# Stage ends reordered and the row maxima transposed on VectorE instead of TensorE in a three-stage transformer block

**Profiler page.** How to read it: one execution, slowest core, us unless ns; L and a number is a source line. 1 busy time by engine, 2 the same in 40 slices (tenths; PEclk the granted TensorE clock), 3 DMA queues, 4 the chain that set the end, 5 groups by cost and what they waited for, 6 DMA issues and landing times. The chain is left out here.

```text
span 839.4 us, 17463 instructions
## 1 busy us (share of the span) xinstructions
PE 769.9 (92%) x5356; PEld 486.7 (58%) x5356; DVE 581.1 (69%) x813; ACT 418.4 (50%) x849; POOL 233.6 (28%) x436
## 2 busy tenths in 40 slices
PE   4799999999896999999999999999998999969997
PEld 2677888888664445444444444444544445548886
DVE  4458646576375688888888887888888774335763
ACT  2434122142012577777777777777766784432121
POOL 3344233342101023112321132113212522036441
PEclk9899999999896699999999999999998999989999
DMA  9735243342774454576447743774468700716711
GB/s 314 215 114 196 84 185 136 137 176 58 221 189 87 56 74 68 70 104 82 65 62 101 93 64 56 96 98 60 67 84 144 183 8 8 163 64 151 196 54 50
DMA packets 66005, 93.01 MB, mean 111 GB/s; under 512 B 26428, under 2 KB 27964, under 8 KB 65644
## 3 DMA queue, kind: packets, MB, share of 16 engines
q1 hardware_dynamic: 65676, 91.70, 51.7%
q10 hardware_dynamic: 288, 0.79, 0.4%
HBM read 56.96 MB, written 34.87 MB: 109 GB/s over the span
## 5 line engine op out<-in xcount | busy, mean ns | idle before, releaser
L1374 ACT ACTIVATE b_probs<-ps 128x512 f32<-128x512 f32 (+2 forms) x640 | 313.5, 559 | 139.9 <-PE ps L1517 135.2
L1093 DVE TENSOR_REDUCE top<-ps 128x2 f32<-128x1024 f32 (+2 forms) x256 | 232.4, 954 | 32.0 <-PE ps L1137 31.2
L1357 POOL TENSOR_SCALAR_AFFINE_SELECT b_probs<-b_probs 128x256 f32<-128x256 f32 x256 | 102.6, 413 | 388.6 <-ACT b_probs L1374 386.1
L1517 PE MATMUL ps<-early_q_pack,early_k_pack 50*128 50x512 f32 (+3 forms) x528 | 154.9, 418 | 2.4 <-ACT b_probs L1374 2.3
L1137 PE MATMUL ps<-early_k_pack,early_q_pack 48*128 48x512 f32 (+3 forms) x440 | 110.3, 381 | 12.8 <-DVE top L1093 12.7
L1533 PE MATMUL ps<-b_probs,v_pack 128*17 128x512 f32 (+3 forms) x1056 | 115.6, 511 | 0.3
L1137 PEld LDWEIGHTS ps<-early_k_pack,early_q_pack 48*128 48x128 f32 x440 | 67.1, 198 | 73.5 <-DVE top L1093 51.1
L1081 DVE TENSOR_REDUCE top<-ps 128x8 f32<-128x1024 f32 x64 | 77.0, 1222 | 40.5 <-PE ps L1152 40.5
L1517 PEld LDWEIGHTS ps<-early_q_pack,early_k_pack 50*128 50x128 f32 x528 | 74.6, 193 | 49.0 <-ACT b_probs L1374 41.6
L1517 PE MATMUL ps<-b_q_pack,b_k_pack 50*128 50x512 f32 (+3 forms) x240 | 69.3, 404 | 1.5 <-DMA b_q_pack<-neg_top 1.0
L609 ACT ACTIVATE a_parts<-ps,a_b_qk 128x512 fp32r<-128x512 f32 x32 | 22.1, 689 | 89.6 <-PE ps L93 46.1
(11 more groups left out here) (176 smaller groups left out, 1189.1 us busy)
## 6 DMA issues: line engine op xcount, KB each, us to landing
early_q_pack<-q_scr SPq DMA_DIRECT2D x66, 128.0 KB, 5.3
q_scr<-a_parts SPq DMA_DIRECT2D x16, 512.0 KB, 2.8
k_scr<-a_parts SPq DMA_DIRECT2D x16, 512.0 KB, 2.8
early_k_pack<-k_scr SPq DMA_DIRECT2D x60, 128.0 KB, 5.8
v_scr<-a_v_tile SPq DMA_DIRECT2D x16, 272.0 KB, 2.1
a_x_in<-x SPq DMA_DIRECT2D x16, 256.0 KB, 2.6
x_scr<-a_x_b SPq DMA_DIRECT2D x16, 256.0 KB, 2.1
o_scr<-o_t SPq DMA_DIRECT2D x128, 32.0 KB
```

The costliest lines, as they stand in the source:

```text
L1093: last = dve.tensor_reduce(kinds(kind, 1, 1)[:, e, :, 0, q], banks[:, :, at:at + w], AX.X, ALU.max)
L1357: pool.affine_select(out=diagonal, in_=diagonal, compare_op=ALU.is_ge, fill=0.0, base=0, pattern=[[0, PAIRS], [1, P]], channel_multiplier= ...
L1374: act.activation(probs[:, s % PBUF, e, pairs[0]:pairs[-1] + 1, 0:w], ps[:, exp_bank(r, j), 0:len(pairs) * w].rearrange("p (r n) -> p r n", ...
L1517: mm = pe.matmul(ps[:, exp_bank(r, j), n * w:(n + 1) * w], k_pack[r][rows_of(e, SROWS), pairs[n], kt * P:(kt + 1) * P], q_pack[r][rows_of( ...
```

**Starting point.**

- time, median of 3 (lowest, highest): 838.05 us (835.38, 840.08)
- profiled execution: its own time, span: 841.36 us, 839.4 us
- granted TensorE clock, mean: 0.963 of full
- PE busy: 769.9 us (92%)
- DVE busy: 581.1 us (69%)
- ACT busy: 418.4 us (50%)
- POOL busy: 233.6 us (28%)

**Task.**

```python
x = x + 0.5 * ffn(layernorm(x))        # x @ kernel + bias + adapters
x = x + attention(layernorm(x))        # 32 heads of 16, causal, softmax(q k^T / 4) v, then @ Wo.T + bo
x = x + 0.5 * ffn(layernorm(x))        # the same weights as above
```

**Change tried.** In stage a the first chunk does its cuts, its adapter products (`b_factors`, `a_factors`) and its loads in another order: only the adapter rows of the first two groups are loaded early, the other six (`b_late`) behind the weights of queries and keys. At the end of stage a the rows of ones and the first maxima go to the queue earlier, the jobs of the ring lie otherwise between the products, and the wait for the last stores moves into stage b. In the attention the ring loses its two turns: DVE negates and cuts the maxima where they lie and transposes them itself, and the rows go through DRAM (`neg_scr`), with a wait on the queue between the two transfers. In the last units of stage b the sums, weights and results of chunk 0 are prepared earlier, and in the last unit also the scaling and cuts of chunk 1; the last store of the attention moves into stage c. The loop over units ends six units before the last instead of three.

```diff
@@ maxima_taker
-    def join(n, c):
+    def join(n, u, c):
+        at = 2 * u + c
         dve.wait_ge(*place_taken[n])
         src = (top[:, 0:2, :], top[:, 2:5, :])[c]
-        dve.tensor_reduce(peak[:, c, :], src.rearrange("p k n -> p n k"), AX.X, ALU.max).then_inc(peak_ok[c].sem, 1)
-
-    def negate(u, c, place):
-        turned = ps[0:HG * CT, 2 * place, 0:P]
+        dve.tensor_reduce(peak[:, c, :], src.rearrange("p k n -> p n k"), AX.X, ALU.max).then_inc(neg_step.sem, 1)
+        dve.wait_ge(*neg_step[3 * at])
+        maxima_of = peak[:, c, :].rearrange("p (e k) -> p e k", e=2)
+        hi, lo = [neg[:, c, :].rearrange("p (e s k) -> p s e k", e=2, s=2)[:, n, :, :] for n in range(2)]
+        dve.tensor_scalar(hi, maxima_of, -1.0, None, ALU.mult).then_inc(neg_step.sem, 1)
+        dve.wait_ge(*neg_step[3 * at + 1])
+        dve.scalar_tensor_tensor(out=lo, in0=maxima_of, scalar=-1.0, in1=hi.bitcast(F32), op0=ALU.mult,
+                                 op1=ALU.subtract).then_inc(neg_step.sem, 1)
+        dve.wait_ge(*neg_step[3 * at + 2])
         dve.wait_ge(*neg_in[c][u - 1])
-        dve.tensor_scalar(neg_top[:, c, 0, :], turned, -1.0, None, ALU.mult).then_inc(neg_hi.sem, 1)
-        dve.wait_ge(*neg_hi[2 * u + c])
-        dve.scalar_tensor_tensor(out=neg_top[:, c, 1, :], in0=turned, scalar=-1.0,
-                                 in1=neg_top[:, c, 0, :].bitcast(F32), op0=ALU.mult,
-                                 op1=ALU.subtract).then_inc(place_taken.sem, 1)
+        dve.transpose(neg_top[:, c, :], neg[:, c, :].bitcast(F32)).then_inc(neg_ok.sem, 1)
...
@@ top_maker
-    def turn(job, n, place, u):
-        c = job[1]
-        place_free(n)
-        pe.wait_ge(*peak_ok[c][u + (1 - c)])
-        pe.transpose(ps[0:HG * CT, 2 * place, 0:P], peak[:, c, :], ident[:, :]).then_inc(place_made.sem, 1)
...
-def neg_rows(sp, r, c, taken, packs, neg_top, neg_in):
-    sp.wait_ge(*taken)
+def neg_rows(sp, u, r, c, tops, packs):
+    neg_top, (_, neg_ok, neg_out, neg_scr), neg_in = tops[2], tops[5], tops[7]
+    sp.wait_ge(*neg_ok[2 * u + c])
+    sp.dma_start(neg_scr[c].rearrange("j b i -> b j i"), neg_top[:, c, :]).then_inc(neg_out.sem, 16)
+    sp.wait_ge(*neg_out[2 * u + c])
     for e in range(2):
-        for part in range(2):
-            at = e * HALF + KROWS + part
-            dst = packs[r][0][at:at + 1, c, :, :].rearrange("a r n -> a (r n)").bitcast(F32)
-            src = neg_top[e * PAIRS * CT:(e + 1) * PAIRS * CT, c, part, :].bitcast(F32)
-            sp.dma_start(dst, src).then_inc(neg_in[c].sem, 16)
+        at = e * HALF + KROWS
+        dst = packs[r][0][at:at + 2, c, :, :].rearrange("a r n -> a (r n)").bitcast(F32)
+        src = neg_scr[c].rearrange("(e a k) b i -> e a (k b i)", e=2, a=2)[e]
+        sp.dma_start(dst, src).then_inc(neg_in[c].sem, 16)
...
@@ the rings
-RING = [("turn", 1)] + LOW + MID + DIAGONAL[0] + FULL[0:2] + [("turn", 0)] + FULL[2:8] + HIGH + DIAGONAL[1]
-FIRST = LOW + MID + FULL[0:2] + DIAGONAL[0] + FULL[2:4] + [("turn", 0)] + FULL[4:8] + HIGH + DIAGONAL[1]
-LAST = [("turn", 1)]
+RING = LOW + MID + DIAGONAL[0] + FULL + HIGH + DIAGONAL[1]
+FIRST = LOW + MID + FULL[0:2] + DIAGONAL[0] + FULL[2:8] + HIGH + DIAGONAL[1]
...
-FIRST_AMID = [(), (), (), (6,), (), (10,), (), (15,)]
-FIRST_BEHIND = [(0, 1), (2, 3), (4, 5), (7,), (8, 9), (11, 12), (13, 14), (16, 17, 18)]
+FIRST_AMID = [{}, {}, {}, {6: (6,)}, {}, {}, {}, {4: (14, 15), 10: (16,)}]
+FIRST_BEHIND = [(0, 1), (2, 3), (4, 5), (7,), (8, 9), (10, 11), (12, 13), (17,)]
...
@@ stage_a, SP: the first chunk's loads, and the end
+            load_shared_b(slice(0, GC), b_loaded)
             load_rows(w_raw[2][:, :, :], wvT, w_loaded[2])
-            for at in (RANK, 3 * RANK):
-                sp.dma_start(b_raw[at:at + RANK, :, :],
-                             lora_bs.unsqueeze(1).to_broadcast([RANK, GROUPS, D])).then_inc(b_loaded.sem, 16)
...
-            for at in (0, 2 * RANK):
-                sp.dma_start(b_raw[at:at + RANK, :, :],
-                             b_scr.rearrange("(r b) d -> r b d", b=GROUPS)).then_inc(b_loaded.sem, 16)
+            load_own_b(slice(0, GC), b_loaded)
+            for dst, src in ((biases[:, 0, :], bv), (biases[:, 1, :], bo)):
+                sp.dma_start(dst, src).then_inc(rows_in.sem, 16)
             load_rows(w_raw[0][:, :, :], wqT, w_loaded[0])
             load_rows(w_raw[1][:, :, :], wkT, w_loaded[1])
+            load_shared_b(slice(GC, GROUPS), b_late)
+            load_own_b(slice(GC, GROUPS), b_late)
...
+                    if last and j in (NI + 1, NI + 2):
+                        ones_rows(sp, j - NI - 1, packs01, ones, ones_in)
+                    if last and j == 2 * NI - 2:
+                        neg_rows(sp, 0, 0, 0, tops, packs01)
...
-                if last:
-                    for u in range(2):
-                        ones_rows(sp, u, packs01, ones, ones_in)
-                    neg_rows(sp, 0, 0, place_taken[FIRST.index(("turn", 0))], packs01, neg_top, neg_in)
...
-            for out in parts_out:
-                sp.wait_ge(*out[NCH * 2 * NI // QKBUF - 1])
...
@@ stage_a, PE: the first chunk
                 if first:
+                    b_factors()
                     turn(i, 1)
-                    b_factors()
                     ffn_base(i, 1)
-                    for n in range(2):
-                        pe.wait_ge(*up_taken[n][0])
+                    a_factors()
                     turn(i, 2)
                     turn(i, 3)
-                    a_factors()
...
@@ stage_b, POOL, ACT and DVE of the last unit
-            scale_chunk(pool, 1, o_in, r_in, o_loaded, o_scaled)
+                    if left == 0 and j in SCALE_AT:
+                        pool.wait_ge(*o_loaded[1])
+                        scale_tile(pool, SCALE_AT[j], o_in, r_in, o_scaled)
...
+                        if j in SECOND_AT:
+                            if SECOND_AT[j] == 0:
+                                act.wait_ge(*c_proj_made[CT - 1])
+                            result_hi(SECOND_AT[j], 1)
...
-                for t in range(CT):
-                    take_ffn(t)
+                take_ffn(0)
+                take_ffn(1)
+                result_lo(0, 1)
+                take_ffn(2)
+                result_lo(1, 1)
+                result_lo(2, 1)
+                result_lo(3, 1)
+                take_ffn(3)
...
@@ stage_c
+            store_results(sp, UNITS - 1, 1, o_scr, s_scr, o_t, o_taken, o_out)
...
-            for t in range(CT):
-                result_hi(0, t)
...
-            for t in range(CT):
-                result_lo(0, t)
```

More of the change, by code:

```diff
@@ L57 @@
 NPACK = 3
+QKBUF = 4
 PLACES = 2
@@ L186, in turn_sums, with store_results, load_results, load_reciprocals @@
     dve.reciprocal(sums[:, :], sums[:, :]).then_inc(s_turned.sem, 1)
-def load_chunk(sp, i, row, half, x1_scr, o_scr, r_scr, o_in, r_in, x1_in, o_loaded, x1_loaded, x1_free=None):
+def store_results(sp, u, c, o_scr, s_scr, o_t, o_taken, o_out):
+    sp.wait_ge(*o_taken[2 * u + c])
+    half = slice(c * CH, (c + 1) * CH)
+    for h in range(HG):
+        sp.dma_start(o_scr[bass.ds(u * HG * HD + h * HD, HD), half],
+                     o_t[32 * h:32 * h + HD, c, :]).then_inc(o_out[c].sem, 16)
+    sp.dma_start(s_scr[bass.ds(u * HG, HG), half], o_t[HD:P:32, c, :]).then_inc(o_out[c].sem, 16)
+def load_results(sp, row, half, o_scr, o_in, o_loaded):
     src = o_scr[bass.ds(row * D, D), bass.ds(half * CH, CH)].rearrange("(c p) n -> p c n", p=P)
     sp.dma_start(o_in[:, :, :], src).then_inc(o_loaded.sem, 16)
+def load_reciprocals(sp, row, half, r_scr, r_in, o_loaded):
     for h in range(P // HD):
@@ L251, in build @@
         peak = sb("peak", [P, 2, HG * CT])
-        neg_top = sb("neg_top", [HG * CT, 2, 2, P], F32R)
+        neg = sb("neg", [P, 2, 2 * HG * CT], F32R)
+        neg_top = sb("neg_top", [P, 2, 2 * HG * CT])
         ones = sb("ones", [2, CH], F32R)
+        with ExitStack() as below:
+            o_in, r_in = [below.enter_context(nc.sbuf_tensor(name, [P, NI, CH], F32)) for name in ("o_in", "r_in")]
+        parts = sb("parts", [P, QKBUF, PARTS, CH], F32R)
+        parts_out = [Events(whole.enter_context(nc.semaphore(f"parts_out{n}")), 16, 1) for n in range(QKBUF)]
         values01 = [sb(f"v_pack{n}", [P, QT, HG * VC]) for n in range(2)]
@@ L266, in build @@
         place_taken = Events(whole.enter_context(nc.semaphore("place_taken")), 1, PLACES)
-        peak_ok = [Events(whole.enter_context(nc.semaphore(f"peak_ok{c}")), 1) for c in range(2)]
-        neg_hi = Events(whole.enter_context(nc.semaphore("neg_hi")), 1)
-        neg_in = [Events(whole.enter_context(nc.semaphore(f"neg_in{c}")), 64, 1) for c in range(2)]
+        neg_step, neg_ok = [Events(whole.enter_context(nc.semaphore(name)), 1) for name in ("neg_step", "neg_ok")]
+        neg_in = [Events(whole.enter_context(nc.semaphore(f"neg_in{c}")), 32, 1) for c in range(2)]
+        neg_out = Events(whole.enter_context(nc.semaphore("neg_out")), 16)
```

(104 more changed lines are left out.)

185 lines of the change are left out of this document (92 added, 93 removed).

**Forecast.** PE was taken to bound the kernel almost everywhere, with DVE close behind, so its idle time and slow clock count. Separate stretches add: 16 + 7 + 6 + 4 = 33 us off 838, so 805 us, range 794 to 820.

**After the run.** The edit saved 3.3% of the run time.

The changed kernel took 817.48 us (median of 4 runs, 808.50 to 821.74), the kernel before, timed beside it, 839.07 us (median of 4). The ratio is 0.9665 with a 95% interval of 0.9561 to 0.9769: faster. The profiled execution took 814.04 us, with a span of 812.3 us against 839.4 before and a mean clock of 0.973 against 0.963.

The account below looks back on a forecast made before the run.

Parts of the forecast that it names:

- The main cause, the maxima turned without PE: Middle of the attention: removing both turns takes back 1.0 to 1.2 us per unit, some 16 us over 15 units.
- First chunk: Stage a, before the adapter product: a 4.5 us wait for transfers, now a quarter of the bytes; 4 us less.
- Begin of the attention: Start of stage b: earlier queue issues save about 3 us of gap, perhaps 4 to 5 of slow clock, together 7.
- End of the attention: Before stage c's first product: scaling and cuts done inside the last unit leave about 1 of 6.2 us; 6 us less.
- The way to a slower kernel: Attention units: maxima through DRAM come too late, holding PE 3 us in each of 15 units, about 866 us; slower 0.02.

**Why the prediction was right, and which of its terms were mis-sized.**

It said 805 us, in 794 to 820, for an expected gain of 33 us; measured were 817.48 us (ratio 0.9665, 0.9561 to 0.9769), and 27 us of span in the profiled pair.

- **The main cause, the maxima turned without PE: right.** 16 us over the units were forecast, from 1.0 to 1.2 us per unit. The traces show a unit at full clock go from 27.48 to 26.34 us, and 16.0 us over 14 periods. With the turns alone put back (transpose on PE, negation from PSUM, four direct transfers), and the rest of the change kept, a unit took 27.48 us again and the kernel 827.70 us, against 841.18 for the kernel before. The turns are 16 of the 27 us of the pair; some 4 us of that vary from one execution to the next with the clock.
- **Why they cost that: the size came out, the reason only in part.** The forecast took PE's waits at face value: it meant to get back the wait for the join (0.51 us a unit) and the wait behind the second turn (0.60 us), together 1.11 us. The first went, but PE met DVE elsewhere: its waits for reductions rose from 17.2 to 21.9 us in the span. PE's idle time in a unit fell by only 0.32 us, from 1.58 to 1.26, and its busy time by 0.82 us. That the sum of the two waits comes so near to 1.14 us is in part luck.
- **What the runs show of it.** A wait for the join of 0.50 us, put back by itself, made a unit 0.63 us longer; two transposes of 0.28 us, put back by themselves, made it only about 0.15 us longer. The first turn was a round trip: PE waited for DVE's join, DVE for PE's transpose and then for PE's next scores, 0.67 us of idle DVE. Now DVE goes from the join through the negation to the next reduction without a gap. What the second turn's place cost could not be set apart: holding PE back at that point in the new order made a wait of 1.63 us where the old turn was followed by 0.60 us. So some 0.35 us of the 1.14 stay without a shown cause.
- **The transpose on VectorE.** The Trainium skill (page "VectorE: DVE Perf Modes", section "The three transpose paths") says that VectorE transposes only blocks of 32 by 32, and TensorE a whole tile but into PSUM. The trace agrees as far as it goes: 0.21 us for 128x32 on DVE, into SBUF, and DVE's work for the negation stayed 0.56 us per turn; the blocks themselves no row shows, but they fit the layout of the scratch tensor through which the rows are put together.
- **First chunk: the size came out, with other terms in it.** 4 us were forecast from the wait for the adapter rows. That wait fell from 4.5 to 0.2 us, and the last chunk's first product of the queries came 4.7 us earlier (3.1 us in another execution with the same instructions). But PE got two new waits of 1.4 and 2.9 us for transposed tiles of the same chunk, and the clock of the first 42 us was 1.00 in place of 0.93.
- **Begin of the attention: both parts mis-sized, 3.9 of 7 us in the profiled pair.** 3 us were to come from the gap and 4 to 5 from a clock that stays up behind it. The gap itself gave 1.7 us (a wait of 5.1 us became 3.3). The whole stretch up to the first product of the attention became 3.0 us shorter (from 4.7 to 7.7 us gained), with a clock of 1.00 in place of 0.89 between 215 and 245 us and a new wait of 2.1 us for DVE among the last products of the keys. The clock behind the gap did not stay up: it was 0.57 in the stretch from 245 to 275 us, against 0.72 before, and from there to the join in the first unit only 0.9 us more were gained. In another execution with the same instructions up to stage c, and the same waits of 2.1 and 3.3 us, that join came 13.2 us earlier than before and not 8.6. So the size of this term changes from one execution to the next, from 3.9 to about 10 us, and what decides it no run shows.
- **End of the attention: right about the gap, wrong about what follows.** 6 us were forecast from doing the scaling and the cuts inside the last unit. The wait of 6.2 us ahead of stage c became 1.3 us, and the first product of stage c came 30.5 us earlier. But DVE now waits 8.3 us for the sums of the second batch row before anything else of that stage, and PE runs dry for 3.2 us with slow products behind: 3.4 us are given back, and the term is 2.5 us, not 6. With the sums turned behind the first tile that wait disappeared, and the stage was 2.1 us shorter; then the reciprocals came too late for the next chunk and PE waited 2.3 us there.
- **The way to a slower kernel did not come about.** It was that the maxima's detour through DRAM could come too late. The trip was in time: in the middle of the attention it was 1.9 us from the issue of the transfer out to that of the transfer back with little beside it, and 5.9 us behind 13 loads and the stores, and the rows were still issued 4.6 us before the next unit's first product. PE waited for such rows only once, 2.4 us in all (once, 1.0 us, in the kernel before).

**What to carry to other kernels.**

Where two engines hand tiles to each other through two places, a small job that makes the one wait for the other and back can cost more than its own length: here two jobs with transposes of 0.28 us each cost 1.14 us per unit, of which the transposes alone made 0.15 us and the wait for the join alone 0.63 us. It can pay to let the engine that holds the data finish it, even with more operations. A wait of the bound engine that is taken away may come back at another place, so the sum of its waits is no price list: here the waits in question were 1.11 us a unit and idle time fell by 0.32. When the work ahead of a stage's end is moved, look at what the next stage's first engine waits for: the chain that was hidden behind the gap comes to the front. Compare such changes by a period at full clock, not by spans alone.

**What was not expected of the hardware.**

The granted clock fell more often where PE's waits were longer or more, and also by chance. With PE held one job ahead of DVE, a wait of about 1.63 us beside one of 0.46 us in each unit, PE was busy 184.2 of 200 us, but the mean clock of that stretch was 0.94, and a unit took 27.4 to 31.8 us. With the three waits of the turns put back in the new order, 0.50, 0.80 and 0.51 us beside one of 0.37 us in each unit, it was 0.91. In the kernel before, with waits of 0.51, 0.37 and 0.60 us in a unit, and in the changed kernel, with 0.46, 0.46 and 0.33 us, it was 1.00. Why it fell in one unit and not in the next, with the same waits, no run shows. The Trainium skill (page "TensorE: Matmul & The Clock Gate", section "HAM oscillation — how this bites in real kernels") describes a clock that falls back to half again and again in a loop in which PE waits for transfers. The rows agree in that the clock falls again and again inside a loop with waits; the waits here are shorter, and for DVE.

The changed kernel and the one with the sums turned later have the same instructions until stage c. Their stretches at the begin of the attention, in the changed kernel and then in the other (us; busy us and count of PE, its weight loads, DVE, ACT, POOL; granted clock; DMA share; GB/s):

```profile
245.00:260.00 15.00, 10.76 (x66) 7.24 (x64) 10.93 (x18) 4.51 (x9) 1.35 (x4) 0.65 0.23 67
260.00:275.00 15.00, 15.00 (x92) 6.74 (x86) 8.76 (x11) 6.47 (x13) 1.86 (x5) 0.50 0.99 134
```

```profile
245.00:260.00 15.00, 8.36 (x63) 5.96 (x63) 11.85 (x19) 3.04 (x6) 0.82 (x2) 0.88 0.39 104
260.00:275.00 15.00, 14.38 (x118) 6.40 (x116) 12.48 (x15) 10.16 (x22) 2.36 (x6) 0.89 0.89 117
```

In the second stretch the clock was 0.50 in one and 0.89 in the other, and the first unit, from one join of the maxima to the next, took 36.75 against 30.28 us: 6.5 us, a fifth of what the whole change was to bring. It is the clock and not waiting: in that unit PE stood idle 2.4 us in the slow execution and 3.3 us in the other.
